# Half of the shared expert's down products computed between the last routed expert's gate and up units

**Profile.** One profiled execution on the slowest core, in us unless ns is written; L12 is line 12 of the kernel. 1 busy time (PEld: TensorE's weight loads), 2 busy tenths in 40 slices (PEclk: granted clock), 3 DMA queues, 4 the chain that ended last, 5 costly groups with the idle time before them and its releaser, 6 DMA issues.

```text
span 1727.5 us, 26869 instructions; the slowest of 8 cores (1695.3 to 1727.5 us)
## 1 busy us (share of the span) xinstructions
PE 1536.9 (89%) x11613; PEld 927.3 (54%) x11668; DVE 681.6 (39%) x946; ACT 576.4 (33%) x776; POOL 288.5 (17%) x382
## 2 busy tenths in 40 slices
PE   4999997999999999879999988888888899986795
PEld 1444443666666445424466766767575757654342
DVE  2544664777787655511112221222121211100098
ACT  1211335999999411100011222222222222210212
POOL 3001001000000000131121422333233412110000
PEclk9999997999999999889999998999999999998898
DMA  9979898999999996855799999999999999999865
GB/s 158 175 124 129 113 110 124 132 126 122 138 117 116 130 275 163 238 121 142 139 148 181 225 168 203 219 249 169 198 233 265 169 190 204 216 258 190 227 231 219
DMA packets 66533, 304.55 MB, mean 176 GB/s; under 512 B 26976, under 2 KB 27360, under 8 KB 40800
## 3 DMA queue, kind: packets, MB, share of 16 engines
q0 software_dynamic: 49584, 202.65, 74.7%
q1 hardware_dynamic: 15392, 93.90, 15.9%
q10 hardware_dynamic: 1440, 6.29, 1.1%
HBM read 557.36 MB, written 93.45 MB: 377 GB/s over the span
## 4 chain that ended last, share of the span: by engine, by line
PE 65%; DMA 22%; DVE 6%; issue 3%; POOL 1%; ACT 1%; another core or an unknown queue 0%; DVEq 0%; ACTq 0%; POOLq 0%
DMA gu<-wgu 9%; PE pd L1071 8%; PE Sps L901 7%; PE AOps L930 7%; PE pG L1045 7%; PE pU L1053 6%; PE pQ L857 5%; PE pc L940 5%; PE pU L998 5%; PE pG L990 5%; DMA wd<-wdn_b 4%; DMA wd<-wdn_b,spidx 3%; PE pK L814 3%; PE pV L836 3%; DVE fin L1692 2%
## 5 line engine op out<-in xcount | busy, mean ns | idle before, releaser
L1175 ACT ACTIVATE F<-Sps 128x1024 bf16<-128x1024 f32 x288 | 280.1, 1023 | 18.4 <-PE Sps L908 18.4
L1204 ACT ACTIVATE gs<-pG 128x512 bf16<-128x512 f32 x143 | 85.0, 597 | 510.7 <-PE pG L1045 284.0
L1045 PE MATMUL pG<-ygT,gu 128*128 128x0 bf16 x1872 | 202.5, 259 | 58.4 <-DMA gu<-wgu 39.1
L1071 PE MATMUL pd<-wd,hT 128*128 128x0 bf16 x1408 | 219.9, 306 | 26.7 <-DMA wd<-wdn_b 17.5
L1045 PEld LDWEIGHTS pG<-ygT,gu 128*128 128x128 bf16 x1872 | 155.6, 103 | 79.7 <-DMA gu<-wgu 42.0
L1657 DVE TENSOR_TENSOR hT<-gs,pU 128x512 bf16<-128x512 bf16 x88 | 60.5, 688 | 339.3 <-PE pU L1053 283.6
L1053 PE MATMUL pU<-ygT,gu 128*128 128x0 bf16 x1872 | 188.5, 248 | 6.3 <-issue 6.1
L901 PE MATMUL Sps<-QTA,KTA 70*128 70x512 bf16 (+3 forms) x768 | 174.5, 329 | 4.6 <-DMA QTA<-r_all 4.4
L930 PE MATMUL AOps<-F,VA 128*128 128x512 bf16 (+3 forms) x768 | 172.4, 327 | 0.2 <-ACT F L1175 0.2
L1071 PEld LDWEIGHTS pd<-wd,hT 128*128 128x128 bf16 x1408 | 102.9, 99 | 129.1 <-DMA wd<-wdn_b 18.4
L1053 PEld LDWEIGHTS pU<-ygT,gu 128*128 128x128 bf16 x1872 | 151.9, 100 | 28.9 <-issue 8.2
(11 more groups left out here) (206 smaller groups left out, 1638.1 us busy)
## 6 DMA issues: line engine op xcount, KB each, us to landing
gu<-wgu POOLq DMA_DIRECT2D x95, 1024.0 KB
wdn_b<-wdn POOLq DMA_DIRECT2D x32, 1408.0 KB, 53.6
wd<-wdn_b SPq DMA_DIRECT2D x32, 1408.0 KB
wqT<-wqt POOLq DMA_DIRECT2D x8, 1024.0 KB, 17.9
woT<-wot POOLq DMA_DIRECT2D x16, 512.0 KB, 17.9
y1f<-ACC SPq DMA_DIRECT2D x8, 1024.0 KB, 6.3
fin<-y1f SPq DMA_DIRECT2D x8, 1024.0 KB
rload<-pk SPq DMA_DIRECT2D x8, 1024.0 KB, 8.3
```

The lines of the kernel that those rows point to most:

```text
L1045: i = e.matmul(pG[v % 2][:].shape_from_register(shape), w[:, 128 * a:128 * (a + 1)], yT[:, CAP * a:CAP * (a + 1)].shape_from_register(shap ...
L1071: i = e.matmul(pd[m % 3][:].shape_from_register(shapes[1 + a]), h[fc][:, 128 * a:128 * (a + 1)], wd[d % RWD][:, 512 * fc:512 * (fc + 1)] . ...
L1175: e.activation(F[G % 4][:], Sps[G % 2][:], AF.Exp).then_inc(s_ae, 1)
L1204: e.activation(gs[v % 2][:], pG[v % 2][:], AF.Silu).then_inc(s_es, 1)
```

**Old kernel.**

| what | value |
|---|---|
| time, median of 3 runs | 1728.46 us (1719.66 to 1732.31) |
| the profiled execution's own time | 1729.37 us |
| its span (slowest core) | 1727.5 us |
| TensorE (PE) busy | 1536.9 us, 89% of the span |
| VectorE (DVE) busy | 681.6 us, 39% |
| ScalarE (ACT) busy | 576.4 us, 33% |
| GpSimd (POOL) busy | 288.5 us, 17% |
| chain that ended last, by engine | PE 65%, DMA 22%, DVE 6% |

**Reference program.**

```python
# x: (1, 8192, 2048) f32; 32 heads of 64, 8 key/value heads, window 1024; 8 experts, top 2, d_ffn 1408
x = _layernorm(x + attention(x, wq, wk, wv, wo, q_norm_w, k_norm_w))   # y1 in the kernel
logits = jnp.einsum('td,ed->te', x, gate_w)
topk_w, topk_ids = jax.lax.top_k(jax.nn.softmax(logits, axis=-1), 2)   # weights normalised to sum 1
g = jnp.einsum('td,edf->etf', x, w_gate)
u = jnp.einsum('td,edf->etf', x, w_up)
down = jnp.einsum('etf,efd->etd', silu(g) * u, w_down)
routed = jnp.einsum('te,etd->td', gates, down)
shared = silu(x @ sw_gate) * (x @ sw_up) @ sw_down
x = _layernorm(x + routed + shared)
```

**Patch.** Sixteen of the 32 shared down products, those of quarters 0 and 1, run in pairs behind the last expert's gate and up units 3 to 10. VectorE adds each to a tile `fq` of its own that holds the y1 quarter; columns 1024 to 2047 of y1 come as eight halves `yh`, and the tail reads both. The hidden tensor and two shared down weights are loaded ahead of the last expert's gate and up units; its weights use four ring tiles in place of seven (`LAST_SLOT`). Its last down quarter has a tile of its own, `wdx`. Apart from that, the first half unit of the shared expert's gate and up (`shared_unit(0, 0)`) moves ahead of the last transposes of y1.

```diff
 RGU, RWD, RYG = 7, 3, 5
-SWD_AT = (5, 7, 8, 9)
+LAST_SLOT = (5, 6, 0, 1, 5, 6, 0, 5, 6, 0, 5)
+SD_EARLY = {fc: 2 for fc in range(3, 11)}
...
-    hTs = sb("hTs", 137216, [128, NF * TC], BF16)
-    swd = [sb(f"swd{i}", (51200, 100352, 111616, 122880)[i],
+    hTs = sb("hTs", 140288, [128, NF * TC], BF16)
+    swd = [sb(f"swd{i}", (51200, 10240, 51200, 124928)[i],
               [128, NF * 512], BF16) for i in range(4)]
-    fin = [sb(f"fin{i}", (RA, RA + 8192, 162816, 171008)[i], [128, D], F32)
+    wdx = sb("wdx", 39936, [128, NF * 512], BF16)
+    fq = [sb(f"fq{i}", at, [128, 512], F32) for i, at in enumerate(
+        (21504, 23552, 62464, 64512, 90112, 92160, 94208, 96256,
+         100352, 102400, 104448, 106496, 136192, 138240, 206848, 208896))]
+    yh = [sb(f"yh{i}", (162816 if i < 4 else 108544 - 16384) + 4096 * i,
+             [128, 1024], F32) for i in range(NT)]
+    fin = [sb(f"fin{i}", (67584, 75776, 26624, 39936)[i], [128, D], F32)
            for i in range(4)]
-    rload = [sb(f"rload{i}", 67584 + 8192 * i, [128, 2 * D], BF16)
+    rload = [sb(f"rload{i}", (179200, 190464, 198656)[i], [128, 2 * D], BF16)
              for i in range(3)]
...
     for i, u in enumerate(RING):
-        GU_SLOT[u] = i % RGU
-        GU_PREV[u] = RING[i - RGU] if i >= RGU else None
-        if i >= RGU:
-            GU_NEXT[RING[i - RGU]] = u
+        slot = LAST_SLOT[u[1]] if u[0] == NP - 1 else i % RGU
+        same = [w for w in RING[:i] if GU_SLOT[w] == slot]
+        GU_SLOT[u] = slot
+        GU_PREV[u] = same[-1] if same else None
+        if same:
+            GU_NEXT[same[-1]] = u
         GU_TURN[u] = GU0 + sum(32 if spilled(w[0]) else 16
-                               for w in RING[i % RGU:i + 1:RGU])
+                               for w in same + [u])
...
+        def load_shared_down(e, n):
+            if n == 0:
+                e.wait_ge(s_eu, v_done(NP - 2, 9))
+            r = 128 * (4 * NE + n)
+            e.dma_start(swd[n][:], WDN[r:r + 128, :]
+                        ).then_inc(s_swd[n], 16)
...
+                if i + 2 == len(GROUPS) and c == 9:
+                    load_shared_down(e, 0)
+                if i + 2 == len(GROUPS) and c == 10:
+                    e.wait_ge(s_eu, v_done(main, c))
+                    load_shared_down(e, 1)
+                if i + 1 == len(GROUPS) and c == 7:
+                    e.wait_ge(s_sd, NT)
+                    load_shared_down(e, 2)
+                if i + 1 == len(GROUPS) and c == 9:
+                    e.wait_ge(s_eu, v_done(main, c))
+                    load_shared_down(e, 3)
...
-        for q in range(3):
-            load_down(e, NP - 1, q)
-
+
+        def load_quarter(q, t):
+            e.dma_start(fq[NT * q + t][:],
+                        Y1F[128 * t:128 * (t + 1), 512 * q:512 * (q + 1)]
+                        ).then_inc(s_fq[q], 16)
 
         e.wait_ge(s_eu, v_done(NP - 2, NF - 1))
-        for t in range(2):
-            e.dma_start(fin[t][:], Y1F[128 * t:128 * (t + 1), :]
-                        ).then_inc(s_yl[t], 16)
...
         e.dma_start(hTs[:].rearrange("p (f c) -> p f c", c=TC),
                     HTD.rearrange("f p c -> p f c")).then_inc(s_hl, 16)
-        load_down(e, NP - 1, 3)
+        load_down(e, NP - 1, 0)
+        for t in range(4):
+            load_quarter(0, t)
+        load_down(e, NP - 1, 1)
+        for t in range(4, NT):
+            load_quarter(0, t)
+        load_down(e, NP - 1, 2)
+        for t in range(NT):
+            load_quarter(1, t)
+        e.wait_ge(s_eu, v_done(NP - 1, 3))
+        n = 4 * ORDER[NP - 2] + 3
+        e.wait_ge(s_wcx[n % 4], 16 * (n // 4 + 1))
+        e.dma_start(wdx[:], WDN_B[128 * n:128 * (n + 1), :]
+                    ).then_inc(s_wdx, 16)
         e.wait_ge(s_eu, v_done(NP - 1, NF - 1))
-        for t in range(2, 4):
-            e.dma_start(fin[t][:], Y1F[128 * t:128 * (t + 1), :]
-                        ).then_inc(s_yl[t], 16)
+        for t in range(NT):
+            e.dma_start(yh[t][:], Y1F[128 * t:128 * (t + 1), 1024:2048]
+                        ).then_inc(s_yh[t // 4], 16)
...
-                if u + 4 < NT:
-                    e.wait_ge(s_out[u % 4], OUT0 + 16)
-                    e.dma_start(fin[u % 4][:],
-                                Y1F[128 * (u + 4):128 * (u + 5), :]
-                                ).then_inc(s_yl[u % 4], 16)
...
+        def gathered_transposed(pos, h):
+            a, half = h // 2, h % 2
+            g = 4 * (pos - 1) + a
+            if half == 0:
+                e.wait_ge(s_gt[g % RYG], 16 * (g // RYG + 1))
+            n = 8 * (pos - 1) + h
+            if n >= 1:
+                e.wait_ge(s_gev, n)
+            transposes(e, ptE, Ygt[g % RYG], half).then_inc(s_gtp, 1)
...
+        def shared_unit(fc, th):
+            b = GU_SLOT[0, fc]
+            v = v_of(0, fc) + th
+            if th == 0:
+                e.wait_ge(s_gu[b], GU_TURN[0, fc])
+            if v >= 2:
+                e.wait_ge(s_es, v - 1)
+            elif v == 0:
+                e.wait_ge(s_oad, 2 * NT - 1)
+            for a in range(ND):
+                i = e.matmul(pG[v % 2][:],
+                             gu[b][:, 128 * a:128 * (a + 1)],
+                             y1v[:, a, 512 * th:512 * (th + 1)],
+                             start=(a == 0), stop=(a == ND - 1))
+            i.then_inc(s_eg, 1)
+            if v >= 2:
+                e.wait_ge(s_eh, v - 1)
+            elif v == 0:
+                e.wait_ge(s_oad, 2 * NT)
+            for a in range(ND):
+                i = e.matmul(pU[v % 2][:],
+                             gu[b][:, 2048 + 128 * a:2176 + 128 * a],
+                             y1v[:, a, 512 * th:512 * (th + 1)],
+                             start=(a == 0), stop=(a == ND - 1))
+            i.then_inc(s_eu, 1)
+            if 5 <= fc < 9:
+                if v == v_of(0, 5):
+                    e.wait_ge(s_rd, R_POS)
+                gathered_transposed(1, 2 * (fc - 5) + th)
...
+            if t == NT:
+                shared_unit(0, 0)
...
         def down_quarter(pos, q, h, group):
             d = 4 * (pos - 1) + q
-            if spilled(pos):
+            w = wd[d % RWD]
+            if d == 4 * (NP - 1) - 1:
+                w = wdx
+                e.wait_ge(s_wdx, 16)
+            elif spilled(pos):
                 e.wait_ge(s_wdo[d % RWD], WDO0 + wd_loads(d))
             else:
                 e.wait_ge(s_wd[d % RWD], wd_loads(d))
...
@@ -1071,13 +1111,33 @@
                     i = e.matmul(
                         pd[m % 3][:].shape_from_register(shapes[1 + a]),
                         h[fc][:, 128 * a:128 * (a + 1)],
-                        wd[d % RWD][:, 512 * fc:512 * (fc + 1)]
+                        w[:, 512 * fc:512 * (fc + 1)]
                         .shape_from_register(shapes[1 + a]),
                         start=(fc == 0), stop=(fc == NF - 1))
                 i.then_inc(s_ed, 1)
                 if group is not None and turned_at_down(group, q, a):
                     gathered_transposed(*turned_at_down(group, q, a))
 
+        def shared_down_unit(q, t, bank):
+            for fc in range(NF):
+                i = e.matmul(bank[:],
+                             hTs[:, TC * fc + 128 * t:TC * fc + 128 * (t + 1)],
+                             swd[q][:, 512 * fc:512 * (fc + 1)],
+                             start=(fc == 0), stop=(fc == NF - 1))
+            i.then_inc(s_sd, 1)
+
+        def shared_down_early(u):
+            q, t = u // NT, u % NT
+            if u == 0:
+                e.wait_ge(s_hl, 16)
+                e.wait_ge(s_ee, 16 * (NI - 1))
+            if t == 0:
+                e.wait_ge(s_swd[q], SWD0 + 16)
+            if u >= 3:
+                e.wait_ge(s_sa, u - 2)
+            shared_down_unit(q, t, pd[u % 3])
+
+        u = 0
         e.wait_ge(s_rd, R_CNT)
         for n, (main, spill) in enumerate(GROUPS):
             late = GROUPS[n - 1][1] if n else None
@@ -1099,27 +1159,27 @@
                     down_quarter(late, SPILL_DOWN_AT[fc], hTo, None)
                 if turned_at_unit(n, fc):
                     gathered_transposed(*turned_at_unit(n, fc))
+                if n + 1 == len(GROUPS):
+                    for k in range(SD_EARLY.get(fc, 0)):
+                        shared_down_early(u)
+                        u += 1
+            if n + 1 == len(GROUPS):
+                e.wait_ge(s_sa, u)
             columns(main, [(k, k) for k in range(1, 5)])
             e.wait_ge(s_eh, v_of(main, NF - 1) + 1)
             for q in range(4):
                 down_quarter(main, q, hT, n)
 
 
-        e.wait_ge(s_hl, 16)
-        for u in range(4 * NT):
-            t, q = u // 4, u % 4
+        for n in range(2 * NT):
+            t, q = n // 2, 2 + n % 2
             if t == 0:
                 e.wait_ge(s_swd[q], SWD0 + 16)
-            if u >= 7:
-                e.wait_ge(s_sa, u - 6)
-            elif u >= 4:
+            if n >= 7:
```

(82 more changed lines are left out.)

**Predicted.** The prediction took full DMA engines to bound the last expert's stage to about 1,622 us and VectorE to set the tail. Terms +15 - 7 - 3 = +5 us gave 1734 us, range 1709 to 1756.

**Outcome.** Slower: a run takes 0.85% more time than it did.

The changed kernel took 1742.73 us (median of 21 runs) beside 1726.75 us for the kernel before (median of 21); the ratio is 1.0085, 95% interval 1.0059 to 1.011. It is slower, by about 14.7 us by that ratio. In some executions the cores of one die or of both ran at a lower granted clock and took longer; the ratios and intervals leave these out, and where the one profile that fell so (of the run without both waits, cores 4 to 7) is read, its stages are compared on cores 0 to 3 alone.

What follows compares the result with a forecast made beforehand.

Steps and rivals of the forecast that it cites:

- The tail: Behind the last down quarter: VectorE sets the end, so moving 39 us of TensorE work out saves only 7 us.
- The expert stage: Last expert's gate, up and down: TensorE held some 25 us, waits filled only partly, last quarter ends later, 15 us lost.
- The hoisted half unit of the shared gate and up: Ahead of the last y1 transposes: fills a 5.9 us wait, 3 us counted, since transfers limit the experts behind.
- The sum: Whole kernel: +15 (expert stage) - 7 (tail) - 3 (hoisted unit) = +5 us, giving 1734 us.
- The rival for a slower time: Last expert: y1 quarters queue behind hidden tensor until about 1,585 us, TensorE stands; about 1752 us; over 1% slower: 0.34.

**Why the prediction was right in its range and where it was wrong.**

**Main cause.** The change is slower (1.0085 of before, 14.7 us) because it moved 39 us of TensorE work out of the tail, where this work cost nothing, into the last expert's gate and up units, which became 36.6 us longer (72.2 to 108.8 us, with 14 of the 16 products). TensorE's idle time there was not filled: from the first of these units to the last down quarter it was 36.9 us before and 35.9 after, while the busy time rose from 74.4 to 107.9 us (medians of the eight cores). Three runs show the two halves. With 35 us of TensorE's products left out of the tail of the kernel before, the tail took the same 85.5 us: VectorE paces it, with 77.5 us of work in either kernel. With both waits of the early products removed from the changed kernel (for the hidden tensor and for the y1 quarters; transfers and TensorE's work the same), the stage fell from 108.8 to 82.0 us (cores 0 to 3) and the kernel from 1.0085 to 0.9975 of before, though about 9 us of it went again in waits for down weights. And with the waits kept and 35 of the 39 us of work left out, the stage still took 100.9 us. So most of the loss is the waits for operands that land 44 and 60 us into the stage (core 0); the work itself, and the transfers that set the end once the waits are gone, are the smaller part. Half of what the stage lost does not show in the total, as the down quarters and the tail became shorter and the hoisted half unit, which alone makes the kernel 11.7 us faster, came with the change.

**Why the operands come so late.** In the changed kernel's trace, SyncE's queue holds, in this order, the hidden tensor (2.8 MB), a down weight (1.4 MB), four y1 quarters, a down weight and four quarters (SyncE's queue: start, us that the issue took):

```profile
1495.59 0.37 SPq L791 DMA_DIRECT2D hTs<-htd  x1
1496.06 17.29 SPq L573 DMA_DIRECT2D wd<-wdn_b  x1
1513.40 10.60 SPq L781 DMA_DIRECT2D fq<-y1f  x4
1524.11 6.57 SPq L573 DMA_DIRECT2D wd<-wdn_b  x1
1530.72 13.21 SPq L781 DMA_DIRECT2D fq<-y1f  x4
```

while GpSimd's queue brings gate and up weights and shared weights. Between 1,499 and 1,560 us the 16 engines divide themselves so (queue: packets, MB, share of the engines' time):

```profile
q0 software_dynamic: 1211, 6.05, 53.9%
q1 hardware_dynamic: 2940, 8.69, 45.7%
```

The Trainium skill, "DMA: Bandwidth & Descriptors", section "Issuing engines are not separate DMA queues", states that transfers started from sync and gpsimd run on the same 16 DMA engines and interleave; the two shares, which add up to 99.6%, agree. With the engines full, what one queue gains the other loses: when the products were placed behind units 7 to 10, TensorE used the gap for units and so asked for the weights of units 7 to 10 earlier. GpSimd's share up to the first addition was then 63.9%, SyncE's 36.5%; that addition came 84 instead of 60 us into the stage (core 0), and the kernel took 1.0163 of before.

**Point by point.**

- The tail. The prediction said that VectorE sets the tail and that moving 39 us of TensorE work out of it saves 7 us and not 39. The mechanism was right, and the saving was 4.9 us (85.5 to 80.6) with 0.1 us ahead of it: a tile's period fell from 10.1 to 9.2 us in the traces, but two of the first tile's additions now lie behind its first accumulation.
- The expert stage: the step that failed. The prediction expected TensorE to stand some 25 us until the first additions near 1,565 us, which is 47 us into a stage that begins at 1,518 us in the trace of before, and to fill enough of its old waits that the last quarter ends 15 us later. The first addition came 59 us into the stage (median of the cores; 56.6 to 61.1), 12 us later than expected, and TensorE stood 34.7 us on core 0 (30.2 and 4.5). Gate, up and down together grew by 32.2 us (111.8 to 144.0), twice the forecast: almost nothing of the moved work found a wait to fill, because the waits lay ahead of the operands, and behind them thirteen products and six units ran in a row. The last quarter's own tile is in that sum; the down quarters, with two of the early products, took 4.4 us less.
- The hoisted half unit of the shared gate and up. The prediction counted 3 us, holding that transfers limit the experts behind it. Alone it made the kernel 11.7 us faster (0.9932, interval 0.9897 to 0.9968), of which 9.4 us (170.3 to 160.9) lie ahead of the first routed expert. That term was too small by a factor of three to four: what was gained ahead of the experts was not lost again to their transfers, as every later stage stayed as long as before (631.1 us beside 631.4 for the experts). The term also left out what the 5.9 us wait did to the clock: behind it the granted clock was 0.50 (1.2 GHz) on core 1, and the first sixteen gate products took 4.7 to 6.5 us on the eight cores, beside 3.6 where the half unit stood in the wait and the clock stayed at 1.00.
- The sum. Forecast were +15 - 7 - 3 = +5 us and 1734 us; the stages gave 32.2 - 5.0 - 9.7 + 0.9 = +18.4 us in the profiled pair, and the time was 1742.73 us, inside the range of 1709 to 1756 and 0.85% above before. Two errors, 17 us too little loss in the expert stage and 7 us too little gain by the hoisted half unit, partly cancelled. That the time fell in the range is in part luck: the change of 14.7 us is three times the forecast one.
- The rival for a slower time, that the y1 quarters queue behind the hidden tensor until about 1,585 us (67 us into the stage) while TensorE stands and releases no gate and up slot, was nearer to what happened. On core 0 GpSimd got no free slot between 1,510 and 1,553 us, and the first addition, 59 us into the stage, lies between the forecast's 47 and the rival's 67, as the time lies between the forecast's 1734 and the rival's 1752 us. The wait for the hidden tensor, which is longer in the trace, is not the cause by itself: with that wait alone removed the time was 1.0141 of before (interval 1.0089 to 1.0193), and TensorE waited 29.8 us for the quarters instead (core 3).

**What stays open.** Other orders in SyncE's queue (the y1 quarters ahead of the two down weights, which are used some 60 us after the first addition) were not tried. Nor was the ring of four tiles in place of seven tried by itself: with both waits removed, TensorE waited 9.7 and 6.4 us for gate and up weights on cores 0 and 1, so it may cost up to that much.

**What to carry to other kernels.**

Work that hides behind another engine costs nothing where it stands, so moving it elsewhere gains nothing by itself and can cost (the 5 us that the tail did save are VectorE's, which had sixteen additions less to do there): first take it away in a run (the tail did not move by a microsecond) and only then look for a place for it. A wait can be filled only with work whose operands are there before the wait ends; here TensorE waited for transfers on DMA engines that were full, and the work that was to fill them asked for 7.6 MB over the same engines (the hidden tensor 2.8, two shared weights 2.8, the first eight y1 quarters 2.0). When two waits overlap, removing the longer one alone can show nothing (here 1.0141 beside 1.0085 of before, and 0.9975 without both); remove both, and remove the work with the waits kept, to see what each costs.

**What the runs showed of the hardware.**

The issue of a transfer on SyncE, 0.37 us for the hidden tensor, took 17.29 us for the down weight right behind it, and 10.60 and 13.21 us for four y1 quarters, with no semaphore to wait for in between but the down weight's free slot. The Trainium skill, "Perfetto Trace Analysis", section "DMA Instruction — HWDGE (DVE, Sync)", says that the profiled window of such an issue begins when its semaphores are satisfied and ends when its descriptors have been generated and the sequencer is free again, and that more descriptors may be generated than fit in the descriptor buffer; the long issues fall in a stretch where the DMA share is 0.99 to 1.02, which fits a full buffer, though no run here tests it. Shown is that everything behind a long issue in that program starts late: the loads of the first eight quarters, with nothing to wait for, began 18 to 47 us behind the hidden tensor's.

In the changed kernel (core 0) TensorE's granted clock was 1.00 (2.4 GHz) while it worked from 1,499.4 to 1,513.3 us, 0.54 on average over the 30.2 us that it then stood, 0.50 (1.2 GHz) for the first products behind that, to 1,546.4 us, and 1.00 to 1,549.5. The two products there took 6.13 us, where a later pair, at a clock of 1.00, took 4.70.
